# Context laid out a second time with channels on partitions and rotated there by GpSimd, and an earlier place for the query weights' loads

**Profile.** How to read it: one execution, slowest core, us unless ns; L and a number is a source line. 1 busy time by engine, 2 the same in 40 slices (tenths; PEclk the granted TensorE clock), 3 DMA queues, 4 the chain that set the end, 5 groups by cost and what they waited for, 6 DMA issues and landing times.

```text
span 3335.9 us, 47132 instructions
## 1 busy us (share of the span) xinstructions
PE 3279.6 (98%) x17120; PEld 2376.5 (71%) x17152; DVE 2492.2 (75%) x4454; ACT 1266.1 (38%) x3588; POOL 1784.7 (54%) x1499
## 2 busy tenths in 40 slices
PE   6899999999999999999999999999999999989999
PEld 4667777777777777777777777777777777764444
DVE  5668878787887878787878788787878787764443
ACT  3333343434343433334343434343343434342322
POOL 5565646455554646464645556464646465435444
PEclk9899999999999999999999999999999999999999
DMA  6447554544545454545454454545454544547564
GB/s 223 156 159 232 164 184 141 184 156 157 177 150 179 140 194 139 194 136 182 152 176 157 158 179 136 197 137 188 144 182 146 187 149 133 165 151 275 221 227 164
DMA packets 179957, 572.94 MB, mean 172 GB/s; under 512 B 18704, under 2 KB 32912, under 8 KB 158992
## 3 DMA queue, kind: packets, MB, share of 16 engines
q1 hardware_dynamic: 177424, 566.79, 49.8%
q0 software_dynamic: 2304, 3.15, 0.7%
HBM read 507.68 MB, written 68.48 MB: 173 GB/s over the span
## 4 chain that ended last, share of the span: by engine, by line
PE 96%; DVE 1%; POOL 1%; DMA 1%; ACT 0%; issue 0%; SPq 0%; POOLq 0%
PE ps_q L1221 11%; PE ps_q L1137 8%; PE ps_q L1138 8%; PE ps_q L1139 8%; PE ps_out L1137 7%; PE ps_out L1139 7%; PE ps_out L1138 7%; PE ps_big L1137 5%; PE ps_big L1138 5%; PE ps_big L1139 5%; PE ps_big L1352 5%; PE ps_s L1238 4%; PE ps_s L1245 3%; PE ps_s L1137 2%; PE ps_s L1366 2%; PE ps_s L1139 2%
## 5 line engine op out<-in xcount | busy, mean ns | idle before, releaser
L579 POOL TENSOR_TENSOR rot<-rot,turned 128x512 f32<-128x512 f32 x768 | 980.8, 1292 | 1208.1 <-DVE turned L1047 1042.7
L1011 DVE TENSOR_TENSOR acc<-ps_out,acc 128x512 f32<-128x512 f32 x512 | 354.2, 692 | 175.7 <-PE ps_out L1139 162.0
L748 ACT ACTIVATE q_hi<-ps_q 128x512 fp32r<-128x512 f32 x256 | 153.2, 598 | 762.6 <-PE ps_q L1139 762.6
L753 ACT ACTIVATE probs<-ps_s,neg_max 128x128 f32<-128x128 f32 x1024 | 361.2, 370 | 176.7 <-DVE neg_max L1015 176.7
L1137 PE MATMUL ps_out<-v_ring,ctx_hi 128*128 128x512 f32 x1024 | 412.6, 403 | 7.6 <-DVE acc L1011 5.1
L1137 PE MATMUL ps_q<-xt_hi,wq_ring 128*128 128x512 f32 x1024 | 399.5, 390 | 5.0 <-DVE q_lo L990 3.5
L1139 PE MATMUL ps_out<-v_ring,ctx_lo 128*128 128x512 f32 x1024 | 400.3, 391 | 0.0
L1138 PE MATMUL ps_out<-v_ring,ctx_hi 128*128 128x512 f32 x1024 | 399.8, 390 | 0.0
L1138 PE MATMUL ps_q<-xt_lo,wq_ring 128*128 128x512 f32 x1024 | 398.9, 390 | 0.0
L1139 PE MATMUL ps_q<-xt_hi,wq_ring 128*128 128x512 f32 x1024 | 398.7, 389 | 0.0
L990 DVE TENSOR_TENSOR q_lo<-ps_q,q_hi 128x512 fp32r<-128x512 f32 x256 | 177.1, 692 | 268.7 <-ACT q_hi L748 268.7
(11 more groups left out here) (145 smaller groups left out, 6528.8 us busy)
## 6 DMA issues: line engine op xcount, KB each, us to landing
wq_ring<-wq_split SPq DMA_DIRECT2D x240, 512.0 KB, 3.3
v_ring<-v_split SPq DMA_DIRECT2D x120, 1024.0 KB, 4.9
kcq_ring<-kcq_split SPq DMA_DIRECT2D x240, 384.0 KB, 3.1
wide<-weight_rows SPq DMA_DIRECT2D x16, 2048.0 KB, 9.2
acc<-x_dram SPq DMA_DIRECT2D x32, 512.0 KB, 4.0
attended<-acc SPq DMA_DIRECT2D x32, 512.0 KB, 5.2
y<-attended SPq DMA_DIRECT2D x16, 1024.0 KB, 6.1
kept<-attended SPq DMA_DIRECT2D x16, 1024.0 KB, 11.4
```

The source lines that it names most:

```text
L579: nc.gpsimd.tensor_tensor(rot[:, at, j], rot[:, at, j], turned[:, j], ALU.add).then_inc(rot_sum, 1)
L753: last = nc.scalar.activation(probs[:, side, b], ps_s[side][:, b * P:(b + 1) * P], ACT.Exp, bias=neg_max[:, side, b:b + 1], accum_out=row_ ...
L1011: nc.vector.tensor_tensor(acc[:, b], ps_out[:], acc[:, b], ALU.add).then_inc(acc_added, 1)
```

**Starting point.**

| what | value |
|---|---|
| median of 3 runs | 3337.76 us (3332.8 to 3342.29) |
| the profiled execution: its time, its span | 3337.85 us, 3335.9 us |
| busy, share of the span: TensorE, VectorE, GpSimd, ScalarE | 98%, 75%, 54%, 38% |
| TensorE's share of the chain that ended last | 96% |
| TensorE busy from 0 to 30, 30 to 80, 80 to 120, 120 to 170 us | 13.55, 36.75, 37.37, 43.66 us |
| from 340 to 540 us: TensorE, VectorE, GpSimd busy | 200.00, 157.94, 112.07 us |
| DMA engines' mean busy share over that stretch | 0.54 |
| VectorE's normalization of the first rows: two operations, from 10.28 us | 2.02 us together |
| GpSimd's two weight splits beside it, from 9.07 us | 2.49 us together |

**Task.**

```python
# x: 64 x 128 x 512; ctx (kv_c): 64 x 128 x 128; H = 16 heads, R = 64
q_big = apply_rope(einsum('bshk,hkq->bshq', (layernorm(x) @ Wq.T) per head, w_kc_q), sin_q, cos_q)
kv_r  = kv_c * cos_k + rotate_half(kv_c) * sin_k       # rotate_half: [-second half, first half]
q_r   = einsum('bshq,hqr->bhsr', q_big, W_qr)
k_r   = einsum('bld,hdr->bhlr', kv_r, W_kr)
attn  = softmax(einsum('bhsr,bhlr->bhsl', q_r, k_r))
ctx_c = einsum('bhsl,bld->bhsd', attn, kv_r)
x = x + concat_heads(einsum('bhsd,hkd->bhsk', ctx_c, w_kc_kv)) @ Wo.T
x = x + experts(layernorm(x))                          # top 2 of 8
```

**Patch.** A second copy of the context is laid out ahead of the run, with channels on partitions and in two versions, one with its halves of channels exchanged. The kernel loads both into `kvt` once the row rotation has read `kv_raw` (which now is the first half of that tile, as `kv_turn` is the second), and GpSimd multiplies them by turned tables and adds them. ScalarE and VectorE split from this tile instead of from `ps_rows`, and the four transposes leave TensorE. GpSimd's first weight splits wait for VectorE's first two normalizations. In each slot of the first group the query weights' loads stand ahead of the store of the split `kcq` weights of side 1.

```diff
-        kv_raw = sb("kv_raw", [P, GB, DC])
+        kvt = sb("kvt", [P, 2, GB, DC])
+        kv_raw, kv_turn = kvt[:, 0], kvt[:, 1]
         kv_next = sb("kv_next", [P, GB, DC])
-        kv_turn = sb("kv_turn", [P, GB, DC])
...
         # the queue of loads and stores
+            def load_kvt(g):
+                sp.wait_ge(kv_roped, g + 1)
+                sp.dma_start(kvt[:].rearrange("p t b l -> p t (b l)"), ctx_turned[g]).then_inc(kvt_loaded, 16)
...
+                if t.p == 4 and t.has_next_group():
+                    load_kvt(t.g + 1)
+                load_wq(t, 0)
+                load_wq(t, 1)
                 if t.splits(0):
                     store_kcq(t.p, 1)
-                load_wq(t, 0)
-                load_wq(t, 1)
...
                 if t.p == 1 and t.has_next_group():
                     load_turned(t.g + 1)
-                    sp.wait_ge(kv_roped, t.g + 1)
-                    sp.dma_start(kv_raw[:], kv_groups[t.g + 1]).then_inc(kv_loaded, 16)
+                    sp.wait_ge(kvt_lo_done, t.g + 1)
+                    sp.dma_start(kv_raw, kv_groups[t.g + 1]).then_inc(kv_loaded, 16)
...
             store_kcq(0, 0)
+            load_kvt(0)
...
         # GpSimd
+            def rotate_turned(g):
+                pool.wait_ge(kvt_loaded, 16 * (g + 2))
+                for i in range(2):
+                    nc.gpsimd.tensor_tensor(kvt[:, i], kvt[:, i], tab_kvt[:, i:i + 1, :].broadcast_to([P, GB, P]),
+                                            ALU.mult).then_inc(kvt_part, 1)
+                pool.wait_ge(kvt_part, 2 * (g + 1))
+                nc.gpsimd.tensor_tensor(kvt[:, 0], kvt[:, 0], kvt[:, 1], ALU.add).then_inc(kvt_roped, 1)
...
+                if t.p == 4 and t.has_next_group():
+                    rotate_turned(t.g + 1)
...
             deviations(0)
+            pool.wait_ge(xn_ready, 2)
             for i in range(3):
                 split_lo(0, i)
...
             nc.gpsimd.tensor_tensor(kr_lo[:], kr_raw[:], kr_hi[:].bitcast(fp32), ALU.subtract).then_inc(kr_lo_done, 1)
+            rotate_turned(0)
             over_slots(pool, slot)
...
         # ScalarE, VectorE: the first slot of a group
-                    act.wait_ge(kvt_done, t.g + 1)
-                    nc.scalar.activation(kvt_hi[:], ps_rows[:], ACT.Copy).then_inc(kvt_hi_done, 1)
+                    act.wait_ge(kvt_roped, t.g + 1)
+                    nc.scalar.activation(kvt_hi[:], kvt[:, 0].rearrange("p b l -> p (b l)"), ACT.Copy).then_inc(kvt_hi_done, 1)
...
-                    nc.vector.tensor_tensor(kvt_lo[:], ps_rows[:], kvt_hi[:].bitcast(fp32), ALU.subtract).then_inc(kvt_lo_done, 1)
+                    nc.vector.tensor_tensor(kvt_lo[:], kvt[:, 0].rearrange("p b l -> p (b l)"), kvt_hi[:].bitcast(fp32),
+                                            ALU.subtract).then_inc(kvt_lo_done, 1)
...
         # TensorE: ahead of the first rows of a group of experts
-                    if t.g < GROUPS:
-                        pe.wait_ge(kvt_lo_done, t.g + 1)
+                    at_least(pe, weight_t_taken, g)
...
         # TensorE: the slot
-                if p == 0 and t.has_group():
-                    if t.splits(2):
-                        pe.wait_ge(v_lo_done, 2 * t.pair(2) + 1)
-                    if t.g == 0:
-                        pe.wait_ge(xt_lo_done, GB)
-                    at_least(pe, weight_t_taken, t.g - 2)
-                    pe.wait_ge(kv_roped, t.g + 1)
-                    for b in range(GB):
-                        last = nc.tensor.transpose(ps_rows[:, b * P:(b + 1) * P], kv_next[:, b], ident[:])
-                    last.then_inc(kvt_done, 1)
...
                     pe.wait_ge(v_lo_done, 2 * t.pair(2) + 1)
-                    if p == 0:
-                        pe.wait_ge(kvt_lo_done, t.g + 1)
                     v_product(t, 1)
...
         # the inputs' layout
+    ctx_t = a["ctx_512"].reshape(GROUPS, GB * P, DC).transpose(0, 2, 1)
+        "ctx_turned_dram": np.stack([ctx_t, np.roll(ctx_t, DC // 2, axis=1)], axis=2),
```

More of the change, by code:

```diff
@@ L67, in units_before, with layer_block @@
     return E * max(0, n - SLOTS)
-def layer_block(nc, x, x_turned, ctx_rows, wq, kcq, qr, kr, kc_kv, wo, rope_q, rope_kv, ident_in, router_in, strip_sum_in, w13, w2, before_in,
+def layer_block(nc, x, x_turned, ctx_rows, ctx_turned, wq, kcq, qr, kr, kc_kv, wo, rope_q, rope_kv, rope_kv_t, ident_in, router_in, strip_sum_in, w13, w2, before_in,
                 wq_split, kcq_split, v_split, attended, w13_b, w2_b, turned_rows, weight_rows, scale_rows, out):
@@ L106, in layer_block @@
         tab_kv = sb("tab_kv", [P, 2, DC])
+        tab_kvt = sb("tab_kvt", [P, 2, P])
         ident = sb("ident", [P, P])
@@ L191, in layer_block @@
         xt_done, xt_hi_done, xt_lo_done = sem("xt_done"), sem("xt_hi_done"), sem("xt_lo_done")
-        kv_part, kv_roped, kvt_done, kvt_hi_done, kvt_lo_done, kv_hi_done, kv_lo_done = (
-            sem("kv_part"), sem("kv_roped"), sem("kvt_done"), sem("kvt_hi_done"), sem("kvt_lo_done"), sem("kv_hi_done"), sem("kv_lo_done"))
+        kv_part, kv_roped, kvt_hi_done, kvt_lo_done, kv_hi_done, kv_lo_done = (
+            sem("kv_part"), sem("kv_roped"), sem("kvt_hi_done"), sem("kvt_lo_done"), sem("kv_hi_done"), sem("kv_lo_done"))
         q_done, q_hi_done, q_lo_done = sem("q_done"), sem("q_hi_done"), sem("q_lo_done")
@@ L201, in layer_block @@
         out_done, acc_added = sem("out_done"), sem("acc_added")
+        kvt_loaded, kvt_part, kvt_roped = sem("kvt_loaded"), sem("kvt_part"), sem("kvt_roped")
         shift_ready, xn_shifted = sem("shift_ready"), sem("xn_shifted")
@@ L489, in _ @@
             sp.dma_start(tab_q[:], rope_q).then_inc(consts_loaded, 16)
-            sp.dma_start(kv_raw[:], kv_groups[0]).then_inc(kv_loaded, 16)
+            sp.dma_start(kv_raw, kv_groups[0]).then_inc(kv_loaded, 16)
+            sp.dma_start(tab_kvt[:], rope_kv_t).then_inc(kvt_loaded, 16)
             sp.dma_start(kr_raw[:], kr).then_inc(kr_loaded, 16)
@@ L561, in rotate_context @@
                 at_least(pool, kv_lo_done, g)
-                nc.gpsimd.tensor_tensor(kv_next[:], kv_raw[:], cos, ALU.mult).then_inc(kv_part, 1)
+                nc.gpsimd.tensor_tensor(kv_next[:], kv_raw, cos, ALU.mult).then_inc(kv_part, 1)
                 for to, of in ((0, half), (half, 0)):
@@ L567, in rotate_context @@
                 pool.wait_ge(kv_part, 3 * (g + 1))
-                nc.gpsimd.tensor_tensor(kv_next[:], kv_next[:], kv_turn[:], ALU.add).then_inc(kv_roped, 1)
+                nc.gpsimd.tensor_tensor(kv_next[:], kv_next[:], kv_turn, ALU.add).then_inc(kv_roped, 1)
             def split_lo(pair, i):
@@ L1424, in _, with program @@
                 down(GROUPS - 1, b)
-def program(nc, x, x_turned, ctx_rows, wq, kcq, qr, kr, kc_kv, wo, rope_q, rope_kv, ident, router_w, strip_sum, w13, w2,
+def program(nc, x, x_turned, ctx_rows, ctx_turned, wq, kcq, qr, kr, kc_kv, wo, rope_q, rope_kv, rope_kv_t, ident, router_w, strip_sum, w13, w2,
             before, out):
@@ L1437, in program @@
     weight_rows = nc.dram_tensor("weight_rows", [GROUPS, E * GB * S], fp32, kind="Internal").ap()
-    layer_block(nc, x, x_turned, ctx_rows, wq, kcq, qr, kr, kc_kv, wo, rope_q, rope_kv, ident, router_w, strip_sum, w13, w2, before,
+    layer_block(nc, x, x_turned, ctx_rows, ctx_turned, wq, kcq, qr, kr, kc_kv, wo, rope_q, rope_kv, rope_kv_t, ident, router_w, strip_sum, w13, w2, before,
                 wq_split, kcq_split, v_split, attended, w13_b, w2_b, turned_rows, weight_rows, scale_rows, out)
@@ L1461, in shape_constants @@
     rope_kv = np.ascontiguousarray(np.stack([cos, sin * sign], axis=1))
+    rope_kv_t = np.ascontiguousarray(rope_kv.transpose(2, 1, 0))
     before = np.zeros((P, E, E), np.float32)
@@ L1465, in shape_constants @@
     strip_sum = np.tile(np.eye(STRIP, E, dtype=np.float32), (KT, 1))
-    return rope_q, rope_kv, np.eye(P, dtype=np.float32), before, strip_sum
+    return rope_q, rope_kv, rope_kv_t, np.eye(P, dtype=np.float32), before, strip_sum
 def query_order(np):
@@ L1484 @@
     order = query_order(np)
-    rope_q, rope_kv, ident, before, strip_sum = shape_constants(np)
+    rope_q, rope_kv, rope_kv_t, ident, before, strip_sum = shape_constants(np)
     def packed(parts, *shape):
         return np.ascontiguousarray(np.concatenate(parts, axis=-1)).reshape(shape)
+    ctx_t = a["ctx_512"].reshape(GROUPS, GB * P, DC).transpose(0, 2, 1)
     wq = a["Wq"].reshape(H, K, KT, P).transpose(0, 3, 2, 1)
@@ L1507 @@
         "rope_kv_dram": rope_kv,
+        "rope_kv_t_dram": rope_kv_t,
         "ident_dram": ident,
```

**Predicted.** The prediction took TensorE, busy for 98% of the span, to bound the kernel. It summed 3338 - 7 (transposes) - 10 (early loads) + 1.5 (late split) to about 3322 us, 8 times in 10 between 3308 and 3336.

**Outcome.** Run time went down by 1.1%.

The changed kernel took 3302.09 us (median of 4 runs, 3300.91 to 3303.91) against 3338.35 us before: a ratio of 0.9893, 95% interval 0.9876 to 0.991. The forecast was 3322 us, with 3308 as the lowest end of its range. The profiled execution took 3303.91 us with a span of 3302.1 us.

A forecast was written before the change was run, and what follows sets the result against it.

The forecast's parts named there:

- the main term: First group: query weights' loads that go out as soon as their query is done give back 9 to 10 us.
- a loss of 1.5 us: At the start, GpSimd's new operations hold its next weight split back by 1 to 2 us, taken as lost.
- TensorE's 12.3 us of waits for probabilities: TensorE's waits in six pieces, most read as coming from query weights' loads behind a store that needs GpSimd's split.
- GpSimd's 3.9 us: Three more GpSimd operations a group, 1.3 us each, falling into its idle time in a group's fifth pair.
- the strongest way to slower: GpSimd's new work reaches TensorE in every group: 29 us over 15 groups, start's gain eaten, about 3358 us; slower: 0.10.

**Why the prediction was wrong.**

The direction and the mechanism of the main term were right; the size was not, since two terms of the sum were mis-sized: a gain of 10 us measured 31, and a loss of 1.5 us measured 4.2. The main cause of the measured 36 us (33 us against 3335.41 us, the median of 13 later runs of the kernel before) is the place of the query weights' loads: moved alone, in the kernel before, they brought it from 3335.41 to 3307.09 us, and with everything else of the change but not this move the kernel took 3335.15 us.

- *The four transposes that leave TensorE give 0.44 us in each of 15 groups, about 7 us.* Right. The stretch from the start of the second group's reduced queries to the last ones holds 14 of them and shrank by 6.19 us, 0.44 us each.
- *The loads that go out early give back 9 to 10 us of TensorE's 12.3 us of waits for probabilities.* This is the step that failed: the term was set at 10 us in the sum and measured about 31, 25.2 in the slots and 5.7 at the start. The mechanism was the one named: the load stood behind a store that waits for GpSimd's split, and ScalarE's exponentials behind the split that waits for the load. With ScalarE's order alone turned round, and the loads as late as ever, the kernel took 3311.93 us. The waits came back too: with the loads moved alone they fell from 12.3 to 1.5 us. But the price was taken from this one row of waits, and it was larger in two places. The eight slots from the second of the first group to the first of the next shrank by 25.2 us with the loads moved alone: 12.0 us less idle and 13.2 us less busy time for the same instructions of TensorE, which had run at a lower granted clock (0.92 for the stretch, 0.98 with the loads moved). The row of waits holds nothing of the second half, though the stretches from 30 to 170 us had shown a granted clock of 0.86 to 0.91. Another 5.7 us came in the start, which the forecast did not count; by which way is not shown.
- *GpSimd's new work holds its next weight split back by 1 to 2 us at the start.* Mis-sized, at 1.5 us, because the wrong split was followed. The turned context is loaded only after the row rotation, and GpSimd stood 2.95 us for it. Its split of the query weights came only 1.4 us later (30.83 for 29.39), but the split of `kcq`, which stands behind the new work too, came 5.8 us later (29.88 for 24.07), and TensorE waited 3.5 us for it. With the new work and GpSimd's later first splits together the start grew by 4.2 us beside early loads and by 7.4 us beside late ones, where the delayed split also delayed the store and the loads behind it. This loss, larger by up to 2.7 us than forecast, hid a little of the larger gain.
- *In later groups GpSimd's 3.9 us fall into its idle time.* Right: it was busy for 51 us more in the later stretch (1516.75 for 1465.60), and TensorE's idle time there stayed at 1.7 us. So the strongest way to slower did not occur; its price, 3338 - 7 + 29, adds up to 3360 us and not to the 3358 us given.

The halves of 12.0 and 13.2 us are those of one execution. In 13 runs the kernel before took from 3325.13 us, at a mean granted clock of 0.998, to 3338.98 us, at 0.994; the profiled execution of it (3337.85 us, 0.994) lies near the long end, so the clock's part was smaller in the runs with a higher clock.

On the granted clock: right behind two gaps of TensorE, 2.03 and 1.19 us in one slot of the kernel before, a pair of products took 2.07 us that took 1.02 us in the same slot with early loads, a factor of two, and the granted clock over it read 0.50. With the loads moved alone, such a pair in the next slot, behind a gap of 1.28 us, the only long one of that slot, took 1.12 us at a granted clock of 1.00. The Trainium skill's page "TensorE: Matmul & The Clock Gate" (section "What's actually happening") gives two levels, 1.2 and 2.4 GHz; 0.50 and 2.07 against 1.02 us agree with the lower one.

**What to carry to other kernels.**

On one queue that issues in order, a load that nobody seems to wait for may stand behind a store that waits for the slowest engine; follow its landing through the order of each engine, to the operation that stands behind its first reader. Price a repeated gap of TensorE by the length of its slot against an undisturbed one, not by the row of waits: here, in the profiled execution, the work behind the gaps cost as much again as the gaps (13.2 us beside 12.0). Two changes made together are each to be tried alone: here everything but the move of the loads was worth nothing without the move (3335.15 for 3335.41 us), and 5 us beside it (3302.09 for 3307.09 us).

**What was not expected of the hardware.**

The gaps ahead of the clock's fall were short: in a slot of 30.13 us TensorE sat idle for 3.2 us in all, the granted clock read 0.52 over the second gap (131.50 to 132.69 us) and 0.50 behind it, and that of the whole slot was 0.90.

VectorE ran slower beside GpSimd: before the change, two normalizations took 2.02 us together and a 128x4 operation 1.22 us while GpSimd split weights; after it, with GpSimd made to wait, they took 1.00 and 0.16 us, and TensorE's first transposes began at 11.01 for 11.99 us, although GpSimd's first operation, which the normalizations need, had begun 0.6 us later (8.71 for 8.09). The Trainium skill, in its page "SBUF — State Buffer" (section "SBUF: two separate sides"), has the two engines share a port pair that one of them holds for a whole instruction; these times agree, but no run made GpSimd wait and changed nothing else.
